# A cross network in three layers on one core: where a chunk's products, low parts, roundings and squares stand among its forty slots

## The chip, the cores and the metric

The kernel runs on 1 core of one Trainium2 chip. The metric is the device time of one execution, in microseconds. A core has TensorE (PE), VectorE (DVE), ScalarE (ACT), GpSimd (POOL) and SyncE (SP), which here only starts transfers.

## What is computed

For x of 1024 examples, 39 fields and 16 positions, three layers follow each other, each with 128 outputs:

```python
x0 = x
xk = x
for idx, s in enumerate(CIN_SIZES):          # 128, 128, 128
    fk = fields[idx]                         # 39, 128, 128
    w = weights[idx].reshape(F0, fk, s)
    out = jnp.einsum('bid,bjd,ijs->bsd', x0, xk, w) + biases[idx][None, :, None]
    outs.append(out)
    xk = out
res = jnp.concatenate(outs[1:], axis=1)
return jnp.sum(res, axis=-1)
```

The result has the outputs of layers two and three, summed over the 16 positions: 1024 x 256.

## The kernel before

**Tiling.** The 16384 columns (example and position) go in 32 chunks of 512 (CH), each of 4 blocks of 128 (BPC). Each block goes in 10 slots (NQ), a slot for four of the 39 fields (the last has three), so a chunk has 40 slots, numbered 0 to 39. Each of the engines' programs is written out by hand over chunks and slots, and extra work is hung on slot numbers by the tables of lines 57 to 81. The engines run by themselves and meet at semaphores; a slot number only says in what order an engine executes.

**Layer one** multiplies pairs of fields. For a chunk, VectorE makes six products z (`make_pairs`, L568, the multiply at L594) of 128 rows from xa and xs; from chunk 2 on the first factor is a copy in PSUM, xa_p, that ScalarE makes (`copy_form`, L443; one form for two products). Three buffers z go round. The products are split into a rounded high part zfh (ScalarE, `high_pairs`, L451) and a low part zfl (VectorE, `low_pairs`, L605, L611), and TensorE takes three matmuls per product into o0_p (`layer0`, L702, L719 to L721). A small rest of pairs (12 rows) is squared and rounded on ScalarE (`high_rest`, L434), its low part is made on GpSimd (`low_rest`, L357), and one matmul takes it (L710). The finished o0 is split into o0h (ScalarE, `split_o0`, L428) and o0l (VectorE, `split_low`, L597) after slots 33 and ahead of slot 35. In the first chunk the products go in stages of 128, 128 and 256 columns (FIRST, stages 0, 1 and 2), and in full precision (L728), as do those for chunk 1 (stage 3, made in chunk 0).

**Layer two** fills the slots. TensorE multiplies o0 of a block by the weights of a slot's four fields, in three matmuls high*high, high*low, low*high (`group`, L748, L762 to L764), into one of six PSUM banks p (RING). Groups q = 1, 3, 6 and 8 of a block are scaled by ScalarE into tm (`scale_group`, L468, L477) and summed by GpSimd (su, L385, L397); the others are multiplied and added by VectorE (`mac_group`, L614, L629), 22 instructions in a block. ScalarE scales the very first field (`scale_first`, L459). GpSimd adds both halves up to o1t, ScalarE rounds it to o1h (`high_sum`, L481), GpSimd makes o1l (`low_sum`, L365). `turns` and `ring` (L144 to L166) deal the banks out in turn: each use waits until the one six turns back is read. In the three blocks after a batch's end one bank is lent to layer three, and it is five.

**Layer three** is linear in the sum over positions, so TensorE first sums o1 against a block-diagonal xd of x and a column of ones (`g_sum`, L766, one per block at q = 1, for the block two before), ScalarE copies the result to gs (`copy_g`, L496), and for each batch of 40 blocks (BATCHES; the last has 8) 39 matmuls follow (`layer2`, L778, L789), five to a slot from slot 14 of the chunk after the batch. ScalarE's copy of the result stands at slot 22 (ACT_Y2). xd is filled by 16 small transfers a chunk from xe, a high part of x rows from ScalarE (`high_x`, L489) and a low part from GpSimd (`low_x`, L374).

**Transfers** all stand in SyncE's queue: for each chunk the x rows, then `load_pairs` (xb with the rest, then the six xs and three xa, each behind a wait for the product that reads the old ones), then the diagonal (`load_diagonal`).

**What sets the order around the change**, in the form slot: what.

```python
DVE_AHEAD = {35: 0, 37: 1}                      # products 0, 1 for the chunk after the next
DVE_PAIRS = {5: 2, 7: 3, 14: 4, 17: 5}          # products 2 to 5 for the next chunk
PE_PAIRS = {5: 0, 10: 1, 15: 2, 19: 3, 25: 4, 29: 5, 30: NT}
ACT_FORMS = {1: 1, 11: 2, 24: 0}
ACT_REST = (27, 2)                              # chunk 0, other chunks
ACT_FINE = {39: 0, 2: 1, 9: 2, 12: 3, 18: 4, 21: 5}   # high parts
DVE_FINE = {0: 0, 4: 1, 10: 2, 15: 3, 20: 4, 24: 5}   # low parts
ACT_X = (22, 12)                                # high part of the x rows
```

Of the kernel before, what the change touches and what calls it, by code (L numbers as in the profile page):

```python
# [19 lines left out]
NB = N // 128  # L20
BPC = CH // 128
# [11 lines left out]
NQ = -(-F // 4)  # L33
# [22 lines left out]

DVE_AHEAD = {35: 0, 37: 1}
DVE_PAIRS = {5: 2, 7: 3, 14: 4, 17: 5}
PE_PAIRS = {5: 0, 10: 1, 15: 2, 19: 3, 25: 4, 29: 5, 30: NT}
ACT_FORMS = {1: 1, 11: 2, 24: 0}  # L60
PE_G = 1
PE_LAYER2 = {14 + n: range(5 * n, min(5 * n + 5, F)) for n in range(8)}
DVE_FIRST = {7: ((1, 0), (1, 1), (1, 2)), 9: ((1, 3), (1, 4), (1, 5), (1, 6))}
PE_FIRST = {8: ((1, 0), (1, 1), (1, 2)), 9: ((1, 3), (1, 4), (1, 5), (1, 6))}
DVE_FIRST.update({11 + t: ((2, t),) for t in range(NZ)})
PE_FIRST.update({12 + t: ((2, t),) for t in range(NZ)})
DVE_FIRST.update({25 + t: ((3, t),) for t in range(NT)})
PE_FIRST.update({27 + t: ((3, t),) for t in range(NZ)})
ACT_REST = (27, 2)
FINE = (0, 1, 2, 3, 4, 5)  # L70
ACT_FINE = {39: 0, 2: 1, 9: 2, 12: 3, 18: 4, 21: 5}
DVE_FINE = {0: 0, 4: 1, 10: 2, 15: 3, 20: 4, 24: 5}
SPLIT_FIRST = {10: 1, 19: 2}
ACT_O0 = 3 * NQ + 3
DVE_O0 = 3 * NQ + 5
ACT_Y2 = 22
ACT_WEIGHTS = {0: (3,), 1: (4, 5, 6), 2: (7,), 3: (8, 9)}
DVE_WEIGHTS = {2: 6, 5: 9}
ACT_SUM = 5
ACT_COPY = 3  # L80
ACT_X = (22, 12)

# [89 lines left out]
def cin_kernel(nc: bass.Bass, xp, xq, xr, xt, w0, b0, w1, b1, w2, b2, out, tail):  # L172
# [4 lines left out]
    with ctx:  # L177
# [87 lines left out]
        def _(sp):  # L265
            def load_pairs(st):
# [3 lines left out]
                if c == 0:  # L270
# [8 lines left out]
                    return  # L279
                if c >= 2:  # L280
                    sp.wait_ge(zr_ready, c - 1)
                sp.dma_start(xb[:, :], xr[:, cols]).then_inc(xb_in, 16)
                for t in range(NT):
                    k = t // 2
                    sp.wait_ge(z_ready, made(st - 1, 2 * k + 1))
                    if t % 2 == 0:
                        sp.dma_start(xa[:, k, :], xq[:, k, cols]).then_inc(xa_in[k], 16)
                    sp.dma_start(xs[:, t, :], xp[:, t, cols]).then_inc(xs_in[t], 16)

            def load_rows(c):  # L290
# [59 lines left out]
        def _(pool):  # L350
# [31 lines left out]
            for b in range(NB):  # L382
# [30 lines left out]
        def _(act):  # L413
# [104 lines left out]
            for c in range(NCH):  # L518
                act.wait_ge(xn_in[c % 2], (c // 2 + 1) * 16)
                for slot in range(SLOTS):  # L520
# [5 lines left out]
                    if c == 0 and slot in ACT_WEIGHTS:  # L526
                        for k in ACT_WEIGHTS[slot]:
                            high_weights(k)
                    if c == 0 and slot == 5:
                        act.wait_ge(w0_ready, 3)  # L530
                        act.activation(w0r[:, :], w0s[0:RK, NT, :], ACT.Copy).then_inc(w0h_ready, 1)
                        for k, t in enumerate(FINE):
                            act.activation(w0fh[:, k, :], w0s[:, t, :], ACT.Copy).then_inc(w0h_ready, 1)
                    ahead = LEAD + c + 1 + (slot >= 3 * NQ)
                    if slot in ACT_FINE and LEAD + 1 < ahead <= LEAD + NCH - 1:
                        high_pairs(ahead, ACT_FINE[slot])
                    if slot in ACT_FORMS or c == 0 and slot == 34:
                        k = ACT_FORMS.get(slot, 0) if c else 0
                        form = LEAD + c + 1 + (k == 0)
                        if (c or slot == 34) and LEAD + 1 < form < LEAD + NCH:  # L540
                            copy_form(form, k)
                    if slot == ACT_REST[c > 0] and c + 1 < NCH:
# [24 lines left out]
        def _(dve):  # L567
# [85 lines left out]
            for c in range(NCH):  # L653
                dve.wait_ge(xn_in[c % 2], (c // 2 + 1) * 16)
                for slot in range(SLOTS):
                    if c == 0:
                        if slot == 13:
                            dve.wait_ge(w0h_ready, 1 + len(FINE))
# [11 lines left out]
                    elif slot in DVE_PAIRS and c + 1 < NCH:  # L670
                        make_pairs(LEAD + c + 1, DVE_PAIRS[slot])
                    if slot in DVE_AHEAD and c + 2 < NCH:
                        make_pairs(LEAD + c + 2, DVE_AHEAD[slot])
                    if c and slot in DVE_FINE and c + 1 < NCH:
                        low_pairs(LEAD + c + 1, DVE_FINE[slot])
                    if slot == DVE_O0 and c + 1 < NCH:
# [24 lines left out]
        def _(pe):  # L701
# [64 lines left out]
            def g_sum(b):  # L766

                c, k = b // BPC, b % BPC
                pe.wait_ge(o1l_ready, b + 1)
                if k == 0:  # L770
                    pe.wait_ge(xd_in[c % 2], (c // 2 + 1) * 16 * GB)
                xh, xl = (xd[:, c % 2, a, k, :, :].rearrange("p b f -> p (b f)") for a in range(2))
                dst = place("g", b, min(b + 2, NB - 1))[:, 0:GB * FX]
                pe.matmul(dst, o1h[:, :], xh, start=True, stop=False)  # L774
                pe.matmul(dst, o1h[:, :], xl, start=False, stop=False)  # L775
                pe.matmul(dst, o1l[:, :], xh, start=False, stop=True).then_inc(g_summed, 1)  # L776

# [93 lines left out]
```

## Time and profile before

| what | us |
|---|---|
| median of 3 runs | 1189.33 |
| lowest, highest | 1188.09, 1189.8 |
| the profiled execution | 1190.69 |
| its span, first to last instruction | 1188.8 |
| PE, DVE, ACT, POOL busy | 1160.3, 1029.1, 891.0, 920.3 |

The profile is one execution. An engine's busy time is the time in which at least one of its instructions runs; successive instructions of an engine overlap at their ends, so four that last 0.34 us each take 1.12 us together. A matmul's record is longer than the distance to the next one's start, and it is that distance which tells whether TensorE waited.

### The profile page before, as it was taken

Reading aid. Unit: us, or ns where it says so; the run is one execution under the profiler, and the core shown is the slowest. Engines: PE = TensorE matmul, PEld = TensorE weight load, DVE = VectorE, ACT = ScalarE, POOL = GpSimd, SP = SyncE. Lnnn points to the kernel's source line nnn. Section 1 sums busy time; section 2 is a strip of 40 time slices with the busy share of each in tenths; the row PEclk is TensorE's granted clock in tenths of the full one; section 3 lists DMA queues with packets and bytes.
Section 4 is the critical chain, followed back from the end, with each engine's and each line's share of the span. In section 5 each row is a group of like instructions: output and inputs, shape, how many; then the busy total and the mean of one; then the engine's idle time right before and its main releaser. Section 6 shows DMA issues by size and latency. Waiting matters only on the chain.

```text
span 1188.8 us, 21161 instructions
## 1 busy us (share of the span) xinstructions
PE 1160.3 (98%) x5161; PEld 941.8 (79%) x5161; DVE 1029.1 (87%) x3263; ACT 891.0 (75%) x2847; POOL 920.3 (77%) x967
## 2 busy tenths in 40 slices
PE   5899999999999999999999999999999999999997
PEld 4678888888887788888888887788888878887786
DVE  5899999999998399999999999299999999999375
ACT  4488888888887288888888888288888888887264
POOL 6478888888888288888888888278888888888365
PEclk9999999999999999999999999999999999999999
DMA  7352243333321222122333221312232332222000
GB/s 210 95 174 71 69 142 92 91 94 95 93 90 24 81 69 76 56 91 93 93 94 94 90 65 36 96 60 57 80 94 91 95 94 90 66 65 64 12 6 3
DMA packets 95391, 96.71 MB, mean 81 GB/s; under 512 B 42944, under 2 KB 56816, under 8 KB 95140
## 3 DMA queue, kind: packets, MB, share of 16 engines
q1 hardware_dynamic: 94116, 94.30, 26.2%
q10 hardware_dynamic: 1152, 1.06, 0.3%
q8 instruction: 41, 0.67, 0.2%
q14 instruction: 82, 0.67, 0.2%
HBM read 89.03 MB, written 1.05 MB: 76 GB/s over the span
## 4 chain that ended last, share of the span: by engine, by line
PE 91%; DVE 6%; issue 1%; ACT 1%; DMA 1%; SPq 0%; DVEq 0%; ACTq 0%
PE p L762 23%; PE p L764 23%; PE p L763 23%; PE p L789 5%; PE o_p L719 3%; PE o_p L720 3%; PE o_p L721 3%; DVE acc L629 3%; PE p L774 1%; PE p L775 1%; PE p L776 1%; DVE z L594 1%; DVE zfl L611 1%; DMA gs<-w 1%; PE o_p L728 1%
## 5 line engine op out<-in xcount | busy, mean ns | idle before, releaser
L629 DVE SCALAR_TENSOR_TENSOR acc<-p,xn,acc 128x128 f32<-128x128 f32 x2564 | 709.0, 343 | 106.8 <-PE p L764 106.1
L477 ACT ACTIVATE tm<-p,xn 128x128 f32<-128x128 f32 x2044 | 585.8, 377 | 132.7 <-PE p L764 124.0
L762 PE MATMUL p<-w1h,o0h 128*128 128x512 f32 (+1 forms) x1280 | 511.7, 400 | 5.7 <-DVE acc L629 2.3
L764 PE MATMUL p<-w1h,o0l 128*128 128x512 f32 (+1 forms) x1280 | 499.8, 390 | 0.0
L763 PE MATMUL p<-w1l,o0h 128*128 128x512 f32 (+1 forms) x1280 | 499.6, 390 | 0.0
L397 POOL TENSOR_TENSOR su<-su,tm 128x512 f32<-128x512 f32 x255 | 346.0, 1357 | 86.6 <-issue 30.6
L762 PEld LDWEIGHTS p<-w1h,o0h 128*128 128x128 f32 x1280 | 241.4, 189 | 64.5 <-DVE acc L629 11.6
L764 PEld LDWEIGHTS p<-w1h,o0l 128*128 128x128 f32 x1280 | 241.3, 189 | 52.6
L763 PEld LDWEIGHTS p<-w1l,o0h 128*128 128x128 f32 x1280 | 241.4, 189 | 49.6 <-issue 1.2
L385 POOL TENSOR_TENSOR su<-tm 128x512 f32<-128x512 f32 x128 | 182.4, 1425 | 102.0 <-ACT tm L477 101.8
L611 DVE TENSOR_TENSOR zfl<-z,zfh 128x512 fp32r<-128x512 f32 x180 | 145.8, 810 | 0.0
L408 POOL TENSOR_TENSOR hs<-hs,acc 128x256 f32<-128x256 f32 x127 | 113.1, 890 | 15.0 <-DVE acc L629 5.4
L594 DVE TENSOR_TENSOR z<-xa_p,xs 128x512 f32<-128x512 f32 x180 | 122.9, 683 | 0.3 <-issue 0.3
L457 ACT ACTIVATE zfh<-z 128x512 fp32r<-128x512 f32 x180 | 117.2, 651 | 0.0
L402 POOL TENSOR_TENSOR hs<-su 128x256 f32<-128x256 f32 x128 | 95.6, 747 | 10.0
L465 ACT ACTIVATE t<-p,xn 128x128 f32<-128x128 f32 x128 | 47.6, 372 | 70.8 <-PE p L764 70.6
L487 ACT ACTIVATE o1h<-o1t 128x128 fp32r<-128x128 f32 x127 | 40.9, 322 | 65.7 <-POOL o1t L410 65.6
L719 PE MATMUL o_p<-zfh,w0fh 128*128 128x512 f32 x180 | 72.4, 402 | 1.1 <-DVE zfl L611 1.1
L371 POOL TENSOR_TENSOR o1l<-o1t,o1h 128x128 fp32r<-128x128 f32 x127 | 59.7, 470 | 16.8
L720 PE MATMUL o_p<-zfh,w0fl 128*128 128x512 f32 x180 | 70.6, 392 | 0.0
L721 PE MATMUL o_p<-zfl,w0fh 128*128 128x512 f32 x180 | 70.1, 389 | 0.0
L789 PE MATMUL p<-gs,w2s 128*128 128x320 f32 x234 | 67.2, 434 | 1.7 <-ACT gs L502 1.7
(57 smaller groups left out, 856.4 us busy)
## 6 DMA issues: line engine op xcount, KB each, us to landing
xs<-xp SPq DMA_DIRECT2D x187, 256.0 KB, 4.8
xa<-xq SPq DMA_DIRECT2D x93, 256.0 KB, 4.4
xd<-xe SPq DMA_DIRECT2D x256, 20.0 KB, 2.0
xb<-xr SPq DMA_DIRECT2D x31, 152.0 KB
w2s<-w SPq DMA_DIRECT2D x1, 2496.0 KB, 9.6
xn<-xt SPq DMA_DIRECT2D x31, 78.0 KB, 1.8
gs<-w SPq DMA_DIRECT2D x9, 256.0 KB, 6.2
xs<-xp SPq DMA_DIRECT2D x1, 768.0 KB, 6.7
```

Source lines behind the costliest of these rows:

```text
L385: pool.tensor_tensor(su[:, :], tm[:, 0, :], tm[:, 1, :], ALU.add).then_inc(pool_done, 1)
L397: pool.tensor_tensor(su[:, :], su[:, :], tm[:, k, :], ALU.add).then_inc(pool_done, 1)
L408: pool.tensor_tensor(hs[:, :, :], hs[:, :, :], acc[:, b % 2, :, :], ALU.add).then_inc(pool_done, 1)
L457: act.activation(zfh[:, n % 2, :], z[:, (st * NT + t) % ZR, :], ACT.Copy).then_inc(zfh_ready, 1)
L477: mul = act.activation(tm[:, k, S * j:S * j + S], p_p[BANK["p", g]][:, S * j:S * j + S], ACT.Copy, scale=xn[:, b // BPC % 2, b % BPC, i:i ...
L594: dve.tensor_tensor(z[:, v % ZR, 0:e - a], of, xs[:, t, a:e], ALU.mult)\
L611: dve.tensor_tensor(zfl[:, n % 2, :], z[:, (st * NT + t) % ZR, :], zfh[:, n % 2, :].bitcast(f32), ALU.subtract)\
L629: dve.scalar_tensor_tensor(out=dst, in0=src, scalar=xn[:, b // BPC % 2, b % BPC, i:i + 1], in1=dst if n >= 2 else t0[:, :] if n else b1row ...
L762: pe.matmul(dst, high, wh, start=True, stop=False)
L763: pe.matmul(dst, high, wl, start=False, stop=False)
L764: pe.matmul(dst, low, wh, start=False, stop=True).then_inc(p_ready, 1)
L789: mm = pe.matmul(y2_p[:, 0:n], w2s[:, i, :], gs[:, i, 0:n], start=(i == 0), stop=(i == F - 1))
```

## The change

The tables get other slots, and ACT_FINE, DVE_FINE, DVE_AHEAD and ACT_FORMS become pairs, one for chunk 0 and one for the others. In chunk 0 all products of stage 1 are made at slot 5 (they were at 7 and 9) and multiplied after slot 9, those of stage 2 are made at slots 10 to 14 (11 to 17); w0's high parts go from slot 5 to 22 and its low parts from slot 13 to 33; the split of stage 2's o0 goes from slot 19 to 18. Layer three's pieces and the copy of their result stand one slot later. On GpSimd the low part of the rest goes from a chunk's first block to its third, and that of the x rows from the second to the fourth. SyncE issues xb after the other loads of a chunk instead of ahead of them. The last g sum waits for o1h ahead of its first matmul and for o1l ahead of its third only.

```diff
-DVE_AHEAD = {35: 0, 37: 1}
-DVE_PAIRS = {5: 2, 7: 3, 14: 4, 17: 5}
-PE_PAIRS = {5: 0, 10: 1, 15: 2, 19: 3, 25: 4, 29: 5, 30: NT}
-ACT_FORMS = {1: 1, 11: 2, 24: 0}
+DVE_AHEAD = ({37: 0, 38: 1}, {27: 0, 31: 1})
+DVE_PAIRS = {4: 2, 6: 3, 15: 4, 18: 5}
+PE_PAIRS = {4: 0, 7: 1, 15: 2, 18: 3, 26: 4, 30: 5, 31: NT}
+ACT_FORMS = ({34: (1, 0), 39: (1, 1)}, {11: (0, 2), 24: (1, 0), 36: (1, 1)})
 PE_G = 1
-PE_LAYER2 = {14 + n: range(5 * n, min(5 * n + 5, F)) for n in range(8)}
-DVE_FIRST = {7: ((1, 0), (1, 1), (1, 2)), 9: ((1, 3), (1, 4), (1, 5), (1, 6))}
-PE_FIRST = {8: ((1, 0), (1, 1), (1, 2)), 9: ((1, 3), (1, 4), (1, 5), (1, 6))}
-DVE_FIRST.update({11 + t: ((2, t),) for t in range(NZ)})
-PE_FIRST.update({12 + t: ((2, t),) for t in range(NZ)})
-DVE_FIRST.update({25 + t: ((3, t),) for t in range(NT)})
+PE_LAYER2 = {15 + n: range(5 * n, min(5 * n + 5, F)) for n in range(8)}
+DVE_FIRST = {5: tuple((1, t) for t in range(NZ)), 10: ((2, 0), (2, 1)), 11: ((2, 2),), 13: ((2, 3), (2, 4)),
+             14: ((2, 5), (2, 6))}
+PE_FIRST = {9: tuple((1, t) for t in range(NZ)), 12: ((2, 0), (2, 1)), 13: ((2, 2),), 14: ((2, 3),), 15: ((2, 4),),
+            16: ((2, 5), (2, 6))}
+DVE_FIRST.update({24 + t: ((3, t),) for t in range(NT)})
 PE_FIRST.update({27 + t: ((3, t),) for t in range(NZ)})
-ACT_REST = (27, 2)
+ACT_REST = (27, 16)
 FINE = (0, 1, 2, 3, 4, 5)
-ACT_FINE = {39: 0, 2: 1, 9: 2, 12: 3, 18: 4, 21: 5}
-DVE_FINE = {0: 0, 4: 1, 10: 2, 15: 3, 20: 4, 24: 5}
-SPLIT_FIRST = {10: 1, 19: 2}
+ACT_FINE = ({38: 0, 39: 1}, {7: 2, 9: 3, 18: 4, 22: 5, 30: 0, 37: 1})
+DVE_FINE = ({39: 0}, {2: 1, 10: 2, 13: 3, 21: 4, 25: 5, 33: 0})
+SPLIT_FIRST = {10: 1, 18: 2}
+ACT_W0, DVE_W0 = 22, 33
...
-ACT_Y2 = 22
+ACT_Y2 = 23
...
-ACT_X = (22, 12)
+ACT_X = (22, 25)
...
@@ load_pairs, SyncE
-                if c >= 2:
-                    sp.wait_ge(zr_ready, c - 1)
-                sp.dma_start(xb[:, :], xr[:, cols]).then_inc(xb_in, 16)
                 for t in range(NT):
...
                     sp.dma_start(xs[:, t, :], xp[:, t, cols]).then_inc(xs_in[t], 16)
+                if c >= 2:
+                    sp.wait_ge(zr_ready, c - 1)
+                sp.dma_start(xb[:, :], xr[:, cols]).then_inc(xb_in, 16)
@@ GpSimd, per block
-                elif b % BPC == 1 and 0 < b // BPC < NCH - 1:
+                elif b % BPC == 3 and 0 < b // BPC < NCH - 1:
                     low_x(b // BPC + 1, n + 1)
-                if b % BPC == 0 and 0 < b // BPC < NCH - 1:
+                if b % BPC == 2 and 0 < b // BPC < NCH - 1:
                     low_rest(b // BPC + 1, n + 1)
@@ ScalarE, VectorE, per slot
-                    if c == 0 and slot == 5:
+                    if c == 0 and slot == ACT_W0:
                         act.wait_ge(w0_ready, 3)
...
-                        if slot == 13:
+                        if slot == DVE_W0:
                             dve.wait_ge(w0h_ready, 1 + len(FINE))
@@ g_sum, TensorE
-                pe.wait_ge(o1l_ready, b + 1)
+                if b < NB - 1:
+                    pe.wait_ge(o1l_ready, b + 1)
+                else:
+                    pe.wait_ge(o1h_ready, NB)
...
                 pe.matmul(dst, o1h[:, :], xl, start=False, stop=False)
+                if b == NB - 1:
+                    pe.wait_ge(o1l_ready, NB)
                 pe.matmul(dst, o1l[:, :], xh, start=False, stop=True).then_inc(g_summed, 1)
```

## Rows read from the trace of the kernel before

**Rows 1.** Busy time by stretch: slots 10 to 19, slots 20 to 33, a steady chunk.

```profile
core 0: us, PE busy (x) PEld busy (x) DVE busy (x) ACT busy (x) POOL busy (x), PEclk, DMA share, GB/s
29.19:44.18 14.99, 12.27 (x44) 9.11 (x45) 10.99 (x35) 5.50 (x19) 4.42 (x5) 0.89 0.51 162
44.18:61.48 17.30, 16.46 (x62) 11.06 (x63) 15.09 (x38) 8.78 (x28) 11.00 (x12) 1.00 0.21 64
495.46:529.08 33.62, 33.62 (x152) 27.70 (x151) 31.75 (x102) 27.81 (x90) 28.75 (x31) 1.00 0.27 84
```

**Rows 2.** Waits by line over the whole execution: us, times, longest us.

```profile
PEld p L762 <- DVE acc L629: 11.6, 34, 1.3
PEld p L789 <- ACT gs L502: 3.0, 3, 1.1
PEld o_p L719 <- DVE zfl L611: 1.9, 2, 1.0
```

**Rows 3.** TensorE's instructions at slot 2 of a chunk: start, us, engine, line.

```profile
528.65 0.31 PE L775 MATMUL p<-xd,o1h 128*128 128x320 f32 x1
528.79 0.31 PE L776 MATMUL p<-xd,o1l 128*128 128x320 f32 x1
529.08 0.50 PE L762 MATMUL p<-w1h,o0h 128*128 128x512 f32 x1
529.42 0.39 PE L763 MATMUL p<-w1l,o0h 128*128 128x512 f32 x1
529.65 0.40 PE L764 MATMUL p<-w1h,o0l 128*128 128x512 f32 x1
```

**Rows 4.** VectorE's instructions over the same chunk change, slots 34 to 0.

```profile
523.98 1.13 DVE L629 SCALAR_TENSOR_TENSOR acc<-p,xn,acc 128x128 f32<-128x128 f32 x4 [0.28 <-PE p L764]
525.02 0.68 DVE L594 TENSOR_TENSOR z<-xa_p,xs 128x512 f32<-128x512 f32 x1
525.62 0.74 DVE L601 SCALAR_TENSOR_TENSOR o0l<-o_p,bias,o0h 128x512 fp32r<-128x512 f32 x1
526.28 1.12 DVE L629 SCALAR_TENSOR_TENSOR acc<-p,xn,acc 128x128 f32<-128x128 f32 x4
527.31 0.69 DVE L594 TENSOR_TENSOR z<-xa_p,xs 128x512 f32<-128x512 f32 x1
527.91 1.90 DVE L629 SCALAR_TENSOR_TENSOR acc<-p,xn,acc 128x128 f32<-128x128 f32 x7
529.71 1.11 DVE L611 TENSOR_TENSOR zfl<-z,zfh 128x512 fp32r<-128x512 f32 x1
```

**Rows 5.** Costliest groups: low and high parts of the products, count, busy, mean ns.

```profile
L611 DVE TENSOR_TENSOR zfl<-z,zfh 128x512 fp32r<-128x512 f32 x180 | 145.8, 810 | 0.0
L457 ACT ACTIVATE zfh<-z 128x512 fp32r<-128x512 f32 x180 | 117.2, 651 | 0.0
```

**Rows 6.** ScalarE, one group of a steady chunk.

```profile
525.44 1.14 ACT L477 ACTIVATE tm<-p,xn 128x128 f32<-128x128 f32 x4 [0.18 <-PE p L764]
```

**Rows 7.** GpSimd and VectorE ahead of the longest low part, in chunk 11.

```profile
440.46 1.29 POOL L385 TENSOR_TENSOR su<-tm 128x512 f32<-128x512 f32 x1
440.56 1.73 DVE L611 TENSOR_TENSOR zfl<-z,zfh 128x512 fp32r<-128x512 f32 x1
```

**Rows 8.** Chunk 0, slots 11 to 20: VectorE, GpSimd and the two matmuls that waited.

```profile
31.86 0.76 DVE L594 TENSOR_TENSOR z<-xa,xs 128x256 f32<-128x256 f32 x2
...
34.11 1.29 DVE L660 TENSOR_TENSOR w0fl<-w0s,w0fh 128x128 fp32r<-128x128 f32 x6
...
35.53 1.31 POOL L385 TENSOR_TENSOR su<-tm 128x512 f32<-128x512 f32 x1 [5.80 <-ACT tm L477]
35.74 1.97 DVE L594 TENSOR_TENSOR z<-xa,xs 128x256 f32<-128x256 f32 x2
...
37.17 0.70 PE L728 MATMUL o_p<-z,w0s 128*128 128x256 f32 x2 [1.85 <-DVE z L594]
...
44.18 0.47 PE L762 MATMUL p<-w1h,o0h 128*128 128x512 f32 x1 [0.88 <-ACT o0h L432]
```

**Rows 9.** The last g sum, its first matmul.

```profile
1178.26 0.41 PE L774 MATMUL p<-xd,o1h 128*128 128x320 f32 x1 [2.75 <-DVE o1l L691]
```

More of the change, by code:

```diff
@@ L533, in _ @@
                             act.activation(w0fh[:, k, :], w0s[:, t, :], ACT.Copy).then_inc(w0h_ready, 1)
[L534 to L541, printed above, removed]
+                    if slot in ACT_FINE[c > 0]:
+                        t = ACT_FINE[c > 0][slot]
+                        ahead = c + 1 + (t < 2)
+                        if ahead < NCH:
+                            high_pairs(LEAD + ahead, t)
+                    if slot in ACT_FORMS[c > 0]:
+                        ahead, k = ACT_FORMS[c > 0][slot]
+                        if c + 1 + ahead < NCH:
+                            copy_form(LEAD + c + 1 + ahead, k)
                     if slot == ACT_REST[c > 0] and c + 1 < NCH:
@@ L671, in _ @@
                         make_pairs(LEAD + c + 1, DVE_PAIRS[slot])
[L672 to L675, printed above, removed]
+                    if slot in DVE_AHEAD[c > 0] and c + 2 < NCH:
+                        make_pairs(LEAD + c + 2, DVE_AHEAD[c > 0][slot])
+                    if slot in DVE_FINE[c > 0]:
+                        t = DVE_FINE[c > 0][slot]
+                        ahead = c + 1 + (t < 1)
+                        if ahead < NCH:
+                            low_pairs(LEAD + ahead, t)
                     if slot == DVE_O0 and c + 1 < NCH:
```

## The prediction

> **What bounds the kernel now.** I read the busy times by stretch first, then the waits, then single instructions around a chunk's start, and last chunk 0. In a steady chunk TensorE works 33.62 us out of 33.62, while VectorE is busy 31.75, ScalarE 27.81 and GpSimd 28.75 of them [rows 1]. TensorE is therefore the bound, and moving other engines' work can give only what TensorE now loses to waits. Those losses are small and regular. The waits of its weight loads name four kinds: 34 waits for VectorE's multiply-adds (11.6 us), 3 of layer three for ScalarE's copy of the g sums (3.0 us), 2 of layer one for a low part (1.9 us) [rows 2], and those of chunk 0.
>
> The regular one stands at slot 2 of each chunk. Matmuls of 512 columns start 0.23 us apart (529.42, 529.65) and those of 320 columns 0.14 or 0.15 (528.65, 528.79), but here the next starts 0.29 after 528.79, and its follower 0.34 after it: 0.15 + 0.10 = 0.25 us lost [rows 3]. A gap costs about 0.1 us beyond itself, as the first matmul behind it lasts 0.50 instead of 0.40. Chunks 2 to 30 have it, 29 in all, some 7.2 us; chunk 1 has about 0.5; 11.6 - 7.2 - 0.5 leaves 3.9 us for four longer waits in the blocks just after a batch end, where the ring has five banks.
>
> Why slot 2: its bank was read last by slot 37 of the chunk before. VectorE executes product 0, the low part of o0 and the group of slot 35, then product 1 and the group of slot 37 in one unbroken row from 523.98 on, and the seven multiply-adds from 527.91 include slot 37's four and slot 0's three [rows 4]. The four end at about 529.0, TensorE goes on at 529.08. VectorE is late only there.
>
> **The change, by blocks of ten slots.** Four multiply-adds take 1.04 us of VectorE (523.98 to 525.02), seven 1.80, a product 0.60, the low part of o0 0.66 [rows 4], a low part of a product 0.60 to 1.03 (mean 0.81 long, [rows 5]; I take 0.75). A block has 22 multiply-adds, 5.7 us. Before, VectorE's four blocks have 2 products and 2 low parts, 2 and 2, 0 and 2, 2 and the o0 part: 8.4, 8.4, 7.2, 7.6 us. TensorE's blocks (ten slots and g 7.3 us, 0.69 for each product's three matmuls, 0.24 the rest) are 8.0, 9.3, 8.6, 7.5. So VectorE is over by 0.1 in block 3 and by 0.4 in block 0, next to each other, with up to 1.4 spare elsewhere. After, VectorE has 7.9 (2 products, 1 low part), 8.4, 7.8, 7.7 and TensorE 8.6, 8.6, 8.0, 8.2. No block is over.
>
> By slots, from the start of slot 0: group s can be read some 0.87 us after its first matmul starts. Working the after order through, VectorE ends slot 32 at 29.95, the low part moved to slot 33 at 30.7, slot 34 at 31.75, o0's low part at 32.4, slot 35 at 33.45, slot 37 at 34.5. TensorE wants slot 35's bank at slot 1 of the next chunk, 34.16, and slot 37's at slot 2, 35.30. The slack is **0.7 and 0.8 us** where it was negative. At every other bank it is over 1 us, and each low part is ready 2 us or more before its matmuls. So I cost the chunk starts at minus 7.2 us (29 x 0.25; bounds 0 and 7.2) and chunk 1's at minus 0.5 (bounds 0 and 0.5). In the blocks after a batch end slot 4 waits for slot 0; its multiply-adds now come ahead of the first low part of the chunk and end 1.3 us before TensorE needs them: minus 3.9 (bounds 0 and 3.9).
>
> Low part 3 moves from slot 15 to 13, its matmuls from 19 to 18: five slots of lead instead of four. The two waits for it (1.9 us) arise when the low part lasts 1.73 us beside a GpSimd sum that began 0.1 us earlier [rows 7]; another slot is 0.7 us, and VectorE is less late: minus 1.6 (bounds 0 and 1.9).
>
> Layer three's first piece goes from slot 14 to 15, 0.7 us on, and ScalarE has the squares of the rest, the copy of xn and a high part no longer ahead of its copy of g at slot 13. The wait costs between nothing and 3.0 us for three; I take minus 2.5 [rows 2]. The pieces then end one slot later, and so does the y2 copy (22 to 23); its bank is free for two blocks yet.
>
> ScalarE: its 27.81 us a chunk [rows 1] hold twelve operations of a high part's 0.65 us [rows 5] or so (six high parts, three forms, two squares, o0h) and a short copy of xn; the rest is 4.9 us a block, mostly its four groups of 1.14 [rows 6]. After the change its block 3 gets two high parts, a form and o0h, 4.9 + 2.6 = 7.5 us against TensorE's 8.2; blocks 0 to 2 have 6.2, 7.5 and 6.6 against 8.6, 8.6, 8.0. By slots I get o0h done at 31.3, with VectorE ready for it at 31.75, and group 38 done 1.1 us before its bank is wanted: nothing, with 0.4 us to spare at the tightest place. GpSimd's 28.75 us only move by two blocks: the rest's low part (1.3 us) to block 2, nine slots before its matmul, and that of xn to block 3. Behind the latter SyncE's 16 small loads of the diagonal start twenty slots later and still land some fifteen slots before slot 21 of the next chunk; the next xn and the pair loads queued behind them start about two slots later, 20 slots ahead of their first reader. xb, now last in its chunk's loads, is no longer what these wait behind; it is read in slot 16 of the next chunk. All this is costed at nothing, and 0.3 us a chunk (9 us) if one of these covers were gone.
>
> **Chunk 0.** Slots 10 to 19 take 14.99 us with TensorE busy 12.27 at a granted clock of 0.89; slots 20 to 33 take 17.30 with 16.46 [rows 1]. The 2.7 us idle of the first are two waits: 1.85 for product 2 of stage 2, 0.88 for ScalarE's split of o0 at slot 20 [rows 8]. Product 2 was late because w0's low parts run ahead of it at slot 13 (34.11 to 35.74, 1.6 us); they go to slot 33, where VectorE has no group of its own and TensorE is at long full-precision matmuls. The split moves to slot 18, with two slots of TensorE work to cover it. That is minus 2.6 (bounds 0 and 3.0). Slots 20 to 33 lose 0.84 to late products, now a slot earlier: minus 0.8 (bounds 0 and 0.8; ScalarE gets w0's seven high parts at slot 22, where it too waits for TensorE). Ahead of slot 10 it goes the other way: all seven products of stage 1 come at slot 5, and the first two of stage 2 (0.76 us, [rows 8]) ahead of the o0 part for which slot 10 waits; plus 0.3 (bounds minus 0.8 and plus 1.5). Sum minus 3.1, bounds plus 1.5 and minus 4.6.
>
> These products, and the low parts of every chunk, have both inputs in SBUF. The pair from 35.74 lasts 1.97 us, where 31.86 has 0.76: the first ends just after GpSimd's sum of 35.53 to 36.84 does [rows 8]. The Trainium skill (SBUF — State Buffer, Who interferes with whom) has this as an exclusive lock between VectorE with two SBUF inputs and GpSimd's reads, where the later one blocks fully. Rows 8 agree with it, rows 4 and 7 show less than a full block; what it would do at slot 33 is in rival (b).
>
> **Tail.** The last g sum waits for o1h alone. It starts after o1l now [rows 9]; its first two matmuls, 0.15 us each, would be done by then: minus 0.3 (bounds 0 and 0.5).
>
> **Sum.** -7.2 - 0.5 - 3.9 - 1.6 - 2.5 - 3.1 - 0.3 = -19.1 us. The profiled execution took 1190.69 (span 1188.8), so 1171.6; the median of the runs is 1.36 lower, so **1170.2**. With every bound at its best, -21.6, it is 1167.7, and the lowest of the runs shown lies 1.2 below their median: 1166.5.
>
> **Rivals.** (a) *VectorE's lateness moves, it does not go.* My slack of 0.7 at slot 35's bank is some 2% of a chunk that VectorE fills to 94%; if it is used up, each chunk loses its 0.25 again at slot 1 or 2. For: [rows 1]. Against: block by block no excess. 1170.2 + 7.2 = 1177.4. (b) *A collision at slot 33.* If a GpSimd sum begins just ahead of the moved low part in every chunk, that part lasts 1.73 us as at 440.56 [rows 7], 0.9 over mine; less the slack of 0.7, plus the gap's 0.1, that is 0.3 us a chunk: 1179. If it waits for a whole sum of 1.29, it takes 1.9 of VectorE's time, 1.15 over mine: 0.55 a chunk, 1186. The second is the Trainium skill's full block (the same page and section). For: in every chunk one low part lasts 1.1 us beside GpSimd [rows 4]. Against: that is a partial meeting, and in block 3 the sum waits for ScalarE's slot 33, which comes later than VectorE's. (c) *Slower: ScalarE's full fourth block makes o0h late.* VectorE's o0 part then waits with slots 35 and 37 queued behind it, and TensorE at slots 1 and 2. It costs 29 us for each microsecond beyond 0.4 + 0.7; the gains are eaten at 0.66 us, so from an o0h 1.7 us later than I reckon the kernel is slower; at 1.8 it takes 1193. Against: its block 3 has 0.7 us spare, the chunk 5.8 [rows 1]. (d) *The waits are a fixed cost* of a chunk's change, laid on VectorE by chance; then only chunk 0, layer three's, the low part's and the tail's waits give, -7.5 us: 1182; the unbroken VectorE row [rows 4] speaks against it.
>
> **Numbers.** Forecast 0.58, (a) 0.22, (b) 0.06 (0.02 of it at 1186), (c) 0.05, (d) 0.04, no change by several of these together 0.05. A measurement of this kernel can tell 0.2%, 2.4 us. Faster 0.90, same 0.05, slower 0.05. The range 1166.5 to 1179 holds the forecast with its bounds, and (a).
>
> **What would show it.** A chunk's period of 33.4 us instead of 33.64; no wait of L762 for the multiply-adds at slot 2; none of L789 for gs and of L719 for zfl; VectorE with short idle times in every block; slots 10 to 19 of chunk 0 below 12.6 us. A period that stays, or a wait of o0l for o0h in each chunk, would prove me wrong.

## The result, and the profile after

The kernel after takes 1173.9 us (median of 4 runs, 1173.67 to 1177.98), the kernel before 1188.93 beside it (1188.09 to 1189.8). The ratio is 0.9882 with a 95% interval of 0.9859 to 0.9904: faster by 1.0 to 1.4%. The forecast was 1170.2 in a range of 1166.5 to 1179. The profiled execution of after took 1173.75, its span is 1172.0, against 1190.69 and 1188.8.

Where the 16.8 us between the two spans lie is read from the starts of the slots' first matmuls in the two traces (L762, which is L767 now):

| stretch | before | after | difference | forecast |
|---|---|---|---|---|
| first instruction to slot 0 | 14.34 | 14.17 | -0.2 | 0 |
| chunk 0, slots 0 to 9 | 14.85 | 17.00 | **+2.15** | +0.3 |
| slots 10 to 19 | 14.99 | 13.03 | -2.0 | -2.6 |
| slots 20 to 33 | 17.30 | 17.42 | **+0.1** | -0.8 |
| slot 34 to the start of chunk 2 | 38.05 | 37.50 | -0.55 | -0.5 |
| chunk 2 to the last slot | 1074.85 | 1060.36 | **-14.5** | -15.2 |
| last slot to the end | 14.40 | 12.48 | -1.9 | -0.3 |

First the steady part. The stretches of the trace of after, chunk 0's three and a steady chunk's 33.42 us (where the engine columns are PE, PEld, DVE, ACT and POOL, then granted clock, DMA share and GB/s):

```profile
14.17:31.17 17.00, 11.94 (x45) 8.97 (x45) 14.77 (x37) 8.30 (x25) 11.87 (x10) 0.94 0.62 165
31.17:44.20 13.03, 12.60 (x45) 9.65 (x45) 7.64 (x26) 5.23 (x19) 3.72 (x5) 0.82 0.59 191
44.20:61.60 17.40, 16.11 (x61) 11.19 (x62) 14.99 (x45) 11.35 (x41) 12.26 (x13) 1.00 0.45 144
495.74:529.16 33.42, 33.42 (x153) 27.73 (x151) 32.77 (x102) 27.88 (x89) 28.97 (x31) 1.00 0.29 87
100.00:1100.00 1000.00, 1000.00 (x4480) 823.72 (x4480) 934.90 (x2875) 795.77 (x2536) 825.23 (x855) 1.00 0.27 82
```

From 100 to 1100 us TensorE is busy for 1000.00 of 1000.00. The period, from one chunk's slot 0 to the next, is 33.41 instead of 33.64. That is 6.0 us in the 26 ordinary chunks from chunk 2 to 30. Two of them (11 and 26) had 0.8 us more each, for the wait for a low part. The three chunks with layer three's pieces (10, 20 and 30) went from 56.6 to 54.4 each, 6.8 us together. VectorE is busy 32.77 of 33.42, where it had 31.75 of 33.62 [rows 1], and no longer late. The chunk change of after, TensorE's row at slot 2 and VectorE's from the low part of o0 (slot 35) to slot 0:

```profile
522.58 0.31 PE L783 MATMUL p<-xd,o1h 128*128 128x320 f32 x1
522.73 0.31 PE L786 MATMUL p<-xd,o1l 128*128 128x320 f32 x1
522.88 0.39 PE L767 MATMUL p<-w1h,o0h 128*128 128x512 f32 x1
523.11 0.39 PE L768 MATMUL p<-w1l,o0h 128*128 128x512 f32 x1
```

```profile
519.19 0.74 DVE L603 SCALAR_TENSOR_TENSOR o0l<-o_p,bias,o0h 128x512 fp32r<-128x512 f32 x1
519.85 2.93 DVE L631 SCALAR_TENSOR_TENSOR acc<-p,xn,acc 128x128 f32<-128x128 f32 x11
522.69 0.35 DVE L631 SCALAR_TENSOR_TENSOR acc<-p,xn,b1row 128x128 f32<-128x128 f32 x1
```

The third matmul of g and slot 2's first are 0.15 apart now (522.73, 522.88), where [rows 3] has 0.29 and a slow one behind it. The eleven multiply-adds from 519.85 are those of slots 35, 37 and 39 in one row, 0.26 each. The first four, slot 35's, are done at 520.96 and TensorE wants that bank at slot 1 (521.74); slot 37's at 522.00, wanted at 522.88. The slack is 0.77 and 0.88 us; the prediction had worked out 0.7 and 0.8.

Four of the waits of after by line (us in total, times, longest). The first three belong to chunk 0 and what runs ahead of it; the fourth replaces the 11.6 us of [rows 2]. Those of layer three's first pieces for gs and of layer one for zfl are gone:

```profile
PE o_p L733 <- DVE z L596: 9.4, 4, 5.4
PE p L767 <- issue: 3.8, 2, 3.3
PE o_p L715 <- DVE w0r L664: 1.3, 1, 1.3
PEld p L767 <- DVE acc L631: 0.5, 2, 0.2
```

Then chunk 0. VectorE, ScalarE and TensorE of after around slot 10:

```profile
22.28 3.75 DVE L596 TENSOR_TENSOR z<-xa,xs 128x128 f32<-128x128 f32 x6
...
25.95 1.34 DVE L581 TENSOR_TENSOR gs<-gs 12x128 f32<-12x128 f32 x1
...
27.23 2.91 DVE L631 SCALAR_TENSOR_TENSOR acc<-p,xn,acc 128x128 f32<-128x128 f32 x11
...
27.87 0.37 ACT L433 ACTIVATE o0h<-o_p,bias 128x128 fp32r<-128x128 f32 x1 [3.71 <-PE o_p L733]
30.07 0.73 DVE L596 TENSOR_TENSOR z<-xa,xs 128x256 f32<-128x256 f32 x2
...
30.73 0.33 DVE L603 SCALAR_TENSOR_TENSOR o0l<-o_p,bias,o0h 128x128 fp32r<-128x128 f32 x1
...
31.17 0.76 PE L767 MATMUL p<-w1h,o0h 128*128 128x512 f32 x1 [3.33 <-issue]
...
59.57 1.29 DVE L662 TENSOR_TENSOR w0fl<-w0s,w0fh 128x128 fp32r<-128x128 f32 x6
...
60.89 0.28 DVE L664 TENSOR_TENSOR w0r<-w0s,w0r 12x128 fp32r<-12x128 f32 x1
61.32 0.47 PE L715 MATMUL o_p<-zr,w0r 76*128 76x512 f32 x1 [1.29 <-DVE w0r L664]
```

The seven products of stage 1 at slot 5 last 5 us, from 22.28 to 27.29; at slots 7 and 9, in the kernel before, they take 3.2. Behind them VectorE has the multiply-adds of slots 5, 7 and 9 still to do, eleven of them, and then two products of stage 2. The last input of slot 10, o0l, is worked at 30.73, though o0h was there at 28.24. TensorE stands for 3.33 us, which the profile puts down to "issue", although it is VectorE that it waits for (e6 shows this); VectorE itself was never idle. Further on, the rest's matmul of slot 33 (L715) waits 1.29 us for w0r, whose low part was moved to slot 33 with the six of w0, behind them.

### The profile page after: what moved, and what is told of

Its sections match the earlier page's. It is cut to its first block, busy times and chain, and to the rows that moved or that the text cites. A ratio compares the mean times of both kernels' runs of the same rounds, so it can differ in the third digit from the quotient of the medians.

```text
span 1172.0 us, 21190 instructions
## 1 busy us (share of the span) xinstructions
PE 1149.4 (98%) x5161; PEld 942.1 (80%) x5161; DVE 1057.7 (90%) x3263; ACT 893.6 (76%) x2847; POOL 931.8 (80%) x967
## 4 chain that ended last, share of the span: by engine, by line
PE 97%; DVE 1%; DMA 1%; issue 1%; SPq 0%; ACT 0%; DVEq 0%
PE p L767 25%; PE p L768 25%; PE p L769 25%; PE p L799 5%; PE o_p L724 4%; PE o_p L725 4%; PE o_p L726 4%; PE p L786 2%; PE p L782 2%; PE p L783 2%; PE o_p L733 1%; DMA gs<-w 1%; PE o_p L715 1%; DVE acc L631 0%; PE p L827 0%
## 5 line engine op out<-in xcount | busy, mean ns | idle before, releaser
L767 PE MATMUL p<-w1h,o0h 128*128 128x512 f32 (+1 forms) x1280 | 508.1, 397 | 5.3 <-issue 3.8
L767 PEld LDWEIGHTS p<-w1h,o0h 128*128 128x128 f32 x1280 | 241.4, 189 | 55.9 <-issue 5.6
L386 POOL TENSOR_TENSOR su<-tm 128x512 f32<-128x512 f32 x128 | 167.1, 1306 | 40.6 <-ACT tm L478 40.5
L613 DVE TENSOR_TENSOR zfl<-z,zfh 128x512 fp32r<-128x512 f32 x180 | 169.9, 944 | 0.0
L403 POOL TENSOR_TENSOR hs<-su 128x256 f32<-128x256 f32 x128 | 114.0, 891 | 10.0
L409 POOL TENSOR_TENSOR hs<-hs,acc 128x256 f32<-128x256 f32 x127 | 95.2, 749 | 14.6 <-DVE acc L631 4.9
L411 POOL TENSOR_TENSOR o1t<-hs 128x128 f32<-128x128 f32 x127 | 78.1, 615 | 10.0
L372 POOL TENSOR_TENSOR o1l<-o1t,o1h 128x128 fp32r<-128x128 f32 x127 | 67.4, 530 | 17.4 <-ACT o1h L488 0.7
L466 ACT ACTIVATE t<-p,xn 128x128 f32<-128x128 f32 x128 | 50.0, 391 | 30.6 <-PE p L769 30.5
```

Source lines behind the costliest of these rows:

```text
L386: pool.tensor_tensor(su[:, :], tm[:, 0, :], tm[:, 1, :], ALU.add).then_inc(pool_done, 1)
L613: dve.tensor_tensor(zfl[:, n % 2, :], z[:, (st * NT + t) % ZR, :], zfh[:, n % 2, :].bitcast(f32), ALU.subtract)\
L767: pe.matmul(dst, high, wh, start=True, stop=False)
```

## The experiments

Times of chunk 2 to the last slot, and of chunk 0 from its slot 0, are read as in the table above. Ratios are against the kernel before on the same chip.

| kernel | slot 0 to 10 | 10 to 20 | 20 to 34 | chunk 2 to last slot |
|---|---|---|---|---|
| before | 14.85 | 14.99 | 17.30 | 1074.85 |
| after | 17.00 | 13.03 | 17.42 | 1060.36 |
| e1 | 14.86 | 14.94 | 17.28 | 1060.36 |
| e2 | 14.85 | 14.98 | 17.30 | 1066.15 |
| e3 | 17.00 | 12.32 | 17.43 | 1065.46 |
| e4 | 17.01 | 13.79 | 17.45 | 1086.76 |
| e5 | 17.00 | 12.60 | 17.45 | 1061.79 |
| e6 | 16.33 | 12.36 | 17.44 | 1060.36 |
| e7 | 16.99 | 13.26 | 15.91 | 1060.35 |
| e8 | 14.85 | 12.51 | 15.91 | 1060.35 |
| e9 | 14.84 | 12.42 | 15.91 | 1060.35 |
| e10 | 15.32 | 10.88 | 15.91 | 1060.35 |
| e11 | 16.99 | 12.80 | 17.44 | 1061.49 |
| e12 | 16.99 | 12.60 | 17.44 | 1060.65 |

Slots 10 to 19 of after, e3, e4, e5, e7, e11 and e12 have the same code and take 12.32 to 13.79 us. The longer they take, the lower is the mean granted clock over them, from 0.87 in e3 to 0.78 in e4. So a change of less than 1.5 us there is read from the waits, not from this column. Slot 34 to chunk 2 differs too: 37.50 us in after and e6, but 37.82 to 37.85 in e5, e7, e8, e9 and e10 with the same code, where e5's trace has waits of layer one for low parts in chunk 1 again (0.6 us). So chunk 1's gain is 0.2 us as often as the 0.55 of the table above.

e3, e4, e5, e6, e7, e11 and e12 are single executions, so they are compared by the stretches of their traces and not by their times.

**e1: chunk 0's old order in the kernel after.**

```diff
-DVE_FIRST = {5: tuple((1, t) for t in range(NZ)), 10: ((2, 0), (2, 1)), ...
+DVE_FIRST = {7: ((1, 0), (1, 1), (1, 2)), 9: ((1, 3), (1, 4), (1, 5), (1, 6))}
...
-SPLIT_FIRST = {10: 1, 18: 2}
-ACT_W0, DVE_W0 = 22, 33
+SPLIT_FIRST = {10: 1, 19: 2}
+ACT_W0, DVE_W0 = 5, 13
```

> The kernel after the change with chunk 0's order put back (products of stages 1 to 3, w0's high and low parts, the second split); all other chunks as changed. Theory: in the trace of after, chunk 0 gained next to nothing, as slot 10 starts at 31.17 instead of 29.19 and the rest's matmul waits 1.3 us for w0r; so this kernel has the gain of the other chunks whole: slot 10 near 29.2, slot 20 near 44.2, no wait at slot 2 of any later chunk, a time within 1 us of after (1174). Rival: chunk 0's order gave its 3 us and the other chunks gave less; then this is 3 us slower than after.

Ratio 0.9877 (0.986 to 0.9893), as good as after's 0.9882; median 1176.47 against 1190.47 on its chip, 14.0 us less where after has 15.0. Chunk 0 is as before in all three stretches, chunk 2 to the last slot as after to a hundredth. Its time is 2.6 us above after's and not within 1; its profiled tail takes 15.18 us instead of 12.48, which e9 explains. The new order of chunk 0 as a whole is worth nothing that can be measured, and all of the gain comes from the other chunks.

**e2: two products alone.** The kernel before, with

```diff
-DVE_AHEAD = {35: 0, 37: 1}
+DVE_AHEAD = ({35: 0, 37: 1}, {27: 0, 31: 1})
...
```

> The kernel before with one edit: products 0 and 1 for the chunk after the next go from slots 35 and 37 to 27 and 31 on VectorE, in all chunks but the first. Theory (lateness by slots: two products and o0's low part stand within slots 35 to 37): the 0.25 us at slot 2 goes, and most of the 3.9 us behind the batch ends; 8 to 11 us faster than before, about 1178 to 1181. Rival (lateness by blocks: block 0 with two products and two low parts is what is over): the wait stays or moves to slots 5 to 12, 0 to 3 us faster.

Ratio 0.9929 (0.9912 to 0.9946), 8.4 us at 1190; chunk 2 to the end takes 8.7 less. Waits of e2 (L762, L789 and L719 are the lines of [rows 2]):

```profile
PEld p L762 <- DVE acc L629: 3.3, 6, 0.8
PEld p L789 <- ACT gs L502: 3.0, 3, 1.1
PEld o_p L719 <- DVE zfl L611: 2.3, 2, 1.2
```

The 34 waits for the multiply-adds are six, none of them at slot 2 from chunk 2 on, and the period is 33.39. The lateness was one of slots 35 to 37, as the theory had it, and two entries of a table remove it. Three of the six stand at slot 4 behind a batch's end, 0.8 us each. These, layer three's and the low part's waits need the rest of the change.

**e3 and e4: filling the slack.** The kernel after with o0's low part computed once or twice more, into a spare tile, ahead of the real one.

```diff
 def split_low(st):
     dve.wait_ge(o0h_ready, st + 1)
+    if c >= 2:
+        for k in range(1):                    # 2 in e4
...
+            dve.scalar_tensor_tensor(out=spare[:, :], in0=o0_p[:, :], scalar=bias[:, 0:1],
+                                     in1=o0h[:, c % 2, :].bitcast(f32), op0=ALU.add, op1=ALU.subtract)
```

> After, with o0's low part computed once more into a spare tile ahead of the real one at slot 35 (0.66 us of VectorE in 30 chunks, output unchanged). In the trace of after slot 35's bank is read 0.77 us and slot 37's 0.88 us before TensorE wants it. Theory (VectorE's lateness is the only cause of the waits at a chunk's start and what is under the slack is free): no wait returns, 0 to 3 us more than after. Rival (VectorE is so full that any addition is paid): 30 x 0.66 = 20 us more.

> The same with two spare copies, 1.32 us, 0.55 and 0.44 over the two slacks. Theory: the wait returns at slots 1 and 2 of each chunk, about 0.55 us and 0.1 for the gap, 30 times: 17 to 23 us more than after, period 34.0 instead of 33.4. Rival (the waits at slot 2 are a fixed cost that the change took away by other means): nothing more than after.

One more costs 5.1 us over chunk 2 to the last slot (1065.46 - 1060.36), for 20 us of work: more than the 0 to 3 expected, far from 20. It is not spread evenly: 19 of the 30 chunks pay 0.08 us or less, eight pay 0.24 to 0.35, and the three with layer three's pieces 0.6 to 0.9. Two cost 26.4, or 0.88 a chunk, more than the 17 to 23 expected. The waits of e3 and of e4, and where e4's TensorE stands at a chunk's slot 0:

```profile
PEld p L776 <- DVE acc L640: 10.9, 34, 0.7
```

```profile
PEld p L776 <- issue: 23.1, 36, 3.5
PEld p L776 <- DVE acc L640: 16.8, 35, 0.7
```

```profile
236.81 0.74 DVE L612 SCALAR_TENSOR_TENSOR o0l<-o_p,bias,o0h 128x512 fp32r<-128x512 f32 x1
237.04 0.34 PE L778 MATMUL p<-w1h,o0l 128*128 128x384 f32 x1
237.65 0.48 PE L776 MATMUL p<-w1h,o0h 128*128 128x512 f32 x1 [0.27 <-issue]
```

In e3 the wait is at slot 1 (28 of the 34), where the bank of slot 35 is wanted: the tighter of the two places, and not slot 2, where it was before the change. In e4 a second one stands at slot 0 (237.04 to 237.65, where 0.17 is the distance): TensorE waits for o0l itself, which the whole chunk needs and which ends at 237.55. My working had only the two banks. So VectorE's lateness is shown to be the cause of the chunk starts' waits, and the slack there is about one operation of 0.6 us wide.

**e5 and e12: what cured layer three's wait.** e5 puts the pieces back to slots 14 to 21 and the copy to 22. e12 puts back what the change moved on the other engines, and leaves the pieces at 15.

```diff
-PE_LAYER2 = {15 + n: ...                      # e5
-ACT_Y2 = 23
+PE_LAYER2 = {14 + n: ...
+ACT_Y2 = 22
-ACT_REST = (27, 16)                           # e12, with low_x and low_rest in their
-ACT_X = (22, 25)                              # old blocks and xb ahead of the loads
+ACT_REST = (27, 2)
+ACT_X = (22, 12)
```

> After, with layer three's pieces back at slots 14 to 21 and the copy of their result at 22. Two products moved alone left the three waits of the first piece as they were (3.0 us). Theory (the piece stands one slot too early for ScalarE's copy of g): 0.8 us each, 2.5 us more than after in chunks 10, 20 and 30. Rival (it was ScalarE's load ahead of the copy at slot 13, which the other moves took away): below 0.3 us each.

> After, with the squares of the rest back at ScalarE's slot 2 and the rounding of the x rows at 12, their low parts back in GpSimd's first and second block of a chunk, and SyncE's xb ahead of a chunk's loads; VectorE's and TensorE's tables as in after. Theory (this part cured only what layer three's slot did not: with the slot alone put back 1.4 us of the 3.0 returned): 0 to 2 us more than after over chunks 2 to 31, which take 1060.4 there, none of it at slot 2 of a chunk. Rival (VectorE's slack depends on where GpSimd's sums run, so this part is needed at every chunk): 5 us or more.

The waits of the first piece's weight load in e5, and in e12:

```profile
PEld p L799 <- ACT gs L503: 1.9, 3, 0.6
```

```profile
PEld p L799 <- ACT gs L503: 0.5, 3, 0.2
```

Before, it was 3.0 us for three [rows 2]. The slot is worth 1.4 us of the kernel's time (1061.79 - 1060.36), between the theory's 2.5 and the rival's 0.9, so both had a part. That the remaining 1.1 us of waiting (3.0 - 1.9) went by the lighter ScalarE ahead of slot 13 is likely and not shown singly; with the squares and the x rows back there, and the pieces at 15, 0.5 us of waiting returns. e12 as a whole loses only 0.3 us (1060.65), all of it in chunk 2: the squares, the roundings of the x rows and the order of SyncE's loads are nearly free, and not what gave the gain.

**e6 and e7: the two faults of chunk 0 singly.**

```diff
-for st, t in DVE_FIRST.get(slot, ()):         # e6: split_low first, then the products
-    make_pairs(st, t)
 if slot in SPLIT_FIRST:
     split_low(SPLIT_FIRST[slot])
+for st, t in DVE_FIRST.get(slot, ()):
+    make_pairs(st, t)
...
-ACT_W0, DVE_W0 = 22, 33                       # e7
+ACT_W0, DVE_W0, DVE_W0R = 22, 33, 30
...
+if slot == DVE_W0R:                           # w0's rest, taken out of slot 33
+    dve.wait_ge(w0h_ready, 1)
     dve.tensor_tensor(w0r[RH:RH + REST, :], w0s[RH:RH + REST, NT, :], ...
```

> After, with the low part of stage 1's o0 computed ahead of the two products of stage 2 at slot 10 of chunk 0. In after o0h is ready at 28.2, VectorE ends its eleven multiply-adds at 30.1, then takes two products (0.7) and the low part (0.33). Theory (slot 10 waits for VectorE's queue, of which the two products are 0.7 us): slot 10 starts 0.6 to 0.7 us earlier, near 30.5. Rival (SyncE's or the issue's doing, as the wait is listed under issue): slot 10 stays.

> After, with the low part of w0's rest (0.28 us) at slot 30 of chunk 0 instead of behind the six w0 low parts at slot 33. Theory: the rest's matmul of slot 33 no longer waits 1.29 us for it; slots 20 to 33 take 16.0 instead of 17.4 us, the whole 1.3 to 1.4 less. Rival (VectorE's 1.3 us of w0 low parts then hold back slot 34 or 35): half or less of it stays.

e6: slots 0 to 9 take 16.33 instead of 17.00, 0.67 less, as the two products last. e7: slots 20 to 33 take 15.91 instead of 17.42, 1.5 less, of which 1.29 is the wait and 0.1 the slow matmul behind it. Both theories hold. The whole time (1173.6 and 1174.04) doesn't show it: the tails of these two executions take 14.15 and 13.81 us instead of 12.48, for the reason that e9 gives.

**e8: chunk 0 mixed.** Stage 1's products as before the change, e6 and e7, the rest as after.

```diff
-DVE_FIRST = {5: tuple((1, t) for t in range(NZ)), 10: ...
+DVE_FIRST = {7: ((1, 0), (1, 1), (1, 2)), 9: ((1, 3), (1, 4), (1, 5), (1, 6)), 10: ...
```

> After, with stage 1's products as before the change (three at slot 7, four at slot 9), the low part of o0 first at slot 10 and w0's rest at slot 30; stage 2's new order and all else as after. Theory (the products of stage 1 at slot 5 put eleven multiply-adds ahead of the low part of o0; the stage 2 part of the new order is worth 2 us, the w0 rest 1.3): slot 10 near 29.2, slots 10 to 19 about 13.0, slots 20 to 33 about 16.0, 3 to 4 us faster than after. Rival (GpSimd's sums block the products wherever they stand, and the clock takes the rest): slot 10 near 30.5 or later and less than 2 us in all.

Ratio 0.9838 (0.982 to 0.9856), median 1171.57: better than both kernels. Against after it is 5 us by the two ratios, whose intervals just don't overlap (0.9856, 0.9859), 3.5 us by the medians (18.56 less than before on its chip, where after has 15.03) and 4.2 us by the three stretches of chunk 0. The three stretches of chunk 0:

```profile
14.16:29.01 14.85, 12.42 (x44) 9.22 (x45) 11.97 (x36) 8.32 (x25) 11.71 (x10) 1.00 0.72 191
29.01:41.52 12.51, 12.07 (x45) 9.20 (x45) 8.61 (x28) 5.24 (x19) 3.56 (x4) 0.86 0.66 201
41.52:57.43 15.91, 15.91 (x61) 11.28 (x62) 14.52 (x42) 10.20 (x37) 11.99 (x12) 1.00 0.47 148
```

Slots 20 to 33 have no idle time left. With slots 0 to 9 as before (14.85), slots 10 to 19 give 2.5 us and slots 20 to 33 1.4. So the order of chunk 0 was right in two parts and wrong in two, and they cancelled.

**e9 and e10: holding TensorE's clock.** e8 with spare matmuls into a bank that nobody reads, where TensorE stands idle.

```diff
+fill(9, o0_p[:, :])                           # e9
 g_sum(NB - 1)
+fill(2, o0_p[:, :])
...
 for st, t in PE_FIRST.get(slot, ()):          # e10, as well
+    if slot == 9:
+        fill(2, place("p", 10, 1)[:, :])
     layer0(st, t)
+if slot == 9:
+    fill(3, place("p", 10, 1)[:, :])
```

> The kernel of e8 with spare matmuls of 512 columns, written to the free bank o0_p, where TensorE waits at the end: nine ahead of the last g sum, two behind it. In nine profiles the 78 last matmuls take 4.6 to 7.1 us, with a mean granted clock of 0.78 to 1.00 over the tail. Theory (the engine's idle 2.3 us ahead of them lets the clock fall in some executions and not in others, which is most of the 4 us by which runs of one kernel differ): with the gap filled they take 4.6 in every profile, the kernel is 1 to 1.5 us faster than e8 and its runs lie closer. Rival (the level at the end is unrelated to that gap): 4.6 to 7.1 as before, no gain.

> The kernel of e9 with spare matmuls in chunk 0 too, two ahead of each matmul of stage 1's last four products and three behind them, into the bank that slot 10 overwrites. In e8 TensorE is mostly idle from 25.3 to 29.0 and slots 10 to 12 then run partly at 0.43 us a matmul instead of 0.23. Theory: the clock stays up, slots 10 to 12 take 2.1 instead of 3.1 us; 0.5 to 1.5 us faster than e9. Rival (the spare matmuls stand in the way of stage 1's own): slot 10 starts later by as much.

e9 has ratio 0.9826 (0.9811 to 0.9841), e10 0.9821 (0.9804 to 0.9837); the steps from e8 to e9 to e10 lie within the intervals. What the traces show is plain, though. The 78 last matmuls (by line, with their shape; count, busy, mean ns) in before, e5 (the longest, above the 7.1 of the expectation), e8, and e9:

```profile
L817 PE MATMUL p<-w2s,gs 128*64 128x128 f32 x78 | 6.2, 335 | 0.5 <-ACT gs L502 0.5
```

```profile
L827 PE MATMUL p<-w2s,gs 128*64 128x128 f32 x78 | 7.4, 375 | 0.5 <-ACT gs L503 0.5
```

```profile
L829 PE MATMUL p<-w2s,gs 128*64 128x128 f32 x78 | 5.9, 322 | 0.5 <-ACT gs L503 0.5
```

```profile
L835 PE MATMUL p<-w2s,gs 128*64 128x128 f32 x78 | 4.6, 274 | 0.1
```

Filled, they take 4.6 us in both profiles and the runs lie within 2.0 us (e9) and 1.1 us (e10), where e8's lie within 4.1. The granted clock over the whole execution is 0.999 or 1.000 in all eight runs of e9 and e10. In e8 it is 1.000 in the shortest run (span 1166.8) and 0.996 or 0.997 in the other three (1169.5 to 1170.9). In after they happened to take 4.6 too, at a granted clock of 1.00 over the tail, in e5 with the same tail 7.4 at 0.78. In e10 slots 10 to 19 take 10.88 us instead of 12.51; slots 0 to 9 take 0.5 more, by which the spare matmuls stand in the way. e10, at 1168.58, has the lowest median of all, but it can't be told from e9.

**e11: ScalarE's fourth block.** After, with o0h computed once more ahead of the real one.

```diff
 act.wait_ge(z_used, used(st, NT))
+if c >= 2:
...
+    act.activation(spare[:, :], o0_p[:, :], ACT.Identity, bias=bias[:, 0:1]).then_inc(spared, 1)
```

> The kernel after with o0h computed once more into a spare tile ahead of the real one at slot 33, 0.6 to 0.7 us of ScalarE in chunks 1 to 30. It prices rival (c) of the prediction. In after o0h ends 0.19 us before VectorE takes it up, and slot 35's bank is read 0.77 us before TensorE wants it. Theory (slack 0.2 + 0.77 in a row): o0l waits some 0.45 us for o0h in each chunk, but TensorE hardly does; 0 to 4 us more than after. Rival (ScalarE's fourth block is at its limit, each microsecond is paid): 20 us more.

```profile
DVE o0l L609 <- ACT o0h L439: 10.4, 26, 1.8
```

VectorE now waits 0.3 us in most chunks for o0h, and TensorE loses 1.1 us in all (1061.49), in four of the 30 chunks. Rival (c) of the prediction, the one on the slower side, would have needed more than these 0.7 us of ScalarE's time in each chunk.

## Why the prediction was right or wrong

*The bound and the waits' cause* held: TensorE without a gap from 100 to 1100 us, the period 33.41 where I had said 33.4, the waits at slot 2, of layer three's first piece and of layer one's low part gone. One of the signs that I named failed: slots 10 to 19 of chunk 0 were to take below 12.6 us and took 13.03, at a granted clock of 0.82. e2 shows that the row of slots 35 to 37 was the cause of most, and e3 and e4 that putting work back there brings the wait back.

*Chunks 2 to 31* were forecast at -7.2 - 3.9 - 1.6 - 2.5 = -15.2 and measured at -14.5. The gain of an ordinary chunk was 0.23 and not 0.25, the low part's wait was worth its 1.6, and the three chunks with layer three's pieces gave 6.8 where the terms make 7.2 (3 x 0.25, 3.9 and 2.5); how their 6.8 divides between the four longer waits and layer three's was not taken apart further than e2 and e5 do. The slack at slots 35 and 37 came out within 0.1 us of the forecast. Missing from the working was that slot 0 waits for o0l; e4 found it. VectorE's block 0 after the change is 7.65 us by the prediction's own terms (5.7 + 1.2 + 0.75) and not 7.9, which changes nothing that rests on it. The range held the forecast's bounds on the fast side only; with all of them at their worst the kernel would have been 1.5 us slower than before.

*GpSimd's and SyncE's moves* at nothing: e12 says 0.3 us. *ScalarE's block 3* at nothing: e11 says so, with room. (Rival (c)'s 1193 at 1.8 us has the gap's 0.1 a chunk in it, which its 0.66 has not.)

*The collision of rival (b)* did occur, but not at slot 33. The low parts of the products went from a mean of 810 ns [rows 5] to 944:

```profile
L613 DVE TENSOR_TENSOR zfl<-z,zfh 128x512 fp32r<-128x512 f32 x180 | 169.9, 944 | 0.0
```

In most steady chunks those of products 3 and 5 (slots 13 and 25) last 1.23 and 1.45 us, those of slots 33 and 10 0.68; TensorE has no wait at any of them. What decides is where the low part begins against GpSimd's instruction:

```profile
430.40 1.86 POOL L398 TENSOR_TENSOR su<-su,tm 128x512 f32<-128x512 f32 x1 [0.74 <-ACT tm L478]
430.43 0.68 DVE L613 TENSOR_TENSOR zfl<-z,zfh 128x512 fp32r<-128x512 f32 x1
442.85 1.29 POOL L386 TENSOR_TENSOR su<-tm 128x512 f32<-128x512 f32 x1
443.24 1.45 DVE L613 TENSOR_TENSOR zfl<-z,zfh 128x512 fp32r<-128x512 f32 x1
```

The low part from 443.24 ends at 444.69, 0.55 us after the GpSimd sum that had begun before it (444.14). That is no chance: of the 180 low parts in each trace, 86 before and 98 after last longer than 0.72 us, and every one ends 0.54 to 0.56 us after the GpSimd instruction that it began in. So nearly all of a low part's 0.68 us comes behind the whole of the other. The prediction read rows 4 and 7 as less than a full block, and that reading was wrong: the low part of [rows 7] ends at 442.29, again 0.54 after the sum (441.75); of the sum's 1.29 and its own 0.68 us it lacks only the 0.10 that had passed of the sum and 0.14. At 430.40 it is GpSimd's sum that is held up, 1.86 us instead of 1.30, though it began 0.03 us earlier. In chunk 0 the product of the rest from 25.95 lasts 1.34 us instead of 0.27 and ends at 27.29, 0.14 us after the second of GpSimd's two sums. The Trainium skill (SBUF — State Buffer, Who interferes with whom) says that the later of two such instructions waits for the whole of the earlier. The rows agree, but for some starts 0.02 to 0.08 us apart as at 430.40, where the one that is shown second was not held up.

*Chunk 0* is the step that failed: minus 3.1 and minus 0.5 for chunk 1 forecast, minus 0.4 for all up to chunk 2 measured. Two terms of the sum were mis-sized. "Plus 0.3" for the products ahead of slot 10 was plus 2.15. I had costed the two products of stage 2 and let TensorE's readiness, not VectorE's queue, set the low part's time; but the seven products at slot 5 took 5.0 us beside GpSimd's sums, 1.8 more than at slots 7 and 9, and all three groups of multiply-adds then stood ahead of the low part. The upper bound that I gave, plus 1.5, was too low as well. Of the 2.15 the order within slot 10 is 0.67 (e6), the rest the products at slot 5 (e8, where slots 0 to 9 are back at 14.85). "Minus 0.8" for slots 20 to 33 was plus 0.1: the step said that at slot 33 VectorE has no group of its own, and overlooked that w0's rest, made last there, is read by TensorE in the same slot. That wait is 1.3 us, its price 1.5 (e7). Without it the term is minus 1.4, more than forecast.

*The tail* at minus 0.3: the third matmul of the last g sum starts 3.91 us after the last slot's group (1163.38 - 1159.47) instead of 4.28 (1178.66 - 1174.38), minus 0.4, and the 78 last matmuls start 0.3 us earlier by the same measure. The other 1.7 us of the tail (4.6 instead of 6.2 us for these 78) are the clock's in this one execution, which a repeat of the same tail (e5) did not have. The median of the runs moved by 15.0 us, less than the 16.9 of the profiled executions, and that is the figure to hold against the 19.1 forecast: 4 too much, of which chunks 0 and 1 are 3.2 and the steady chunks 0.7.

## What to carry to other kernels

When one engine is full and the others are at 90%, look for the slot where the second engine is late, not for its mean load: three operations bunched within three slots cost 0.25 us in each of 29 chunks, and moving two of them gave 8.7 of 14.5 us. Where work is moved, list who reads each of its results and who stands behind it in its own queue; the two losses of chunk 0 were one of each kind. Measure the slack of a finished schedule by adding one operation at its tightest place; if that is nearly free and the second is not, you know how far it is from the edge.

## What the hardware showed that was not expected

The level of TensorE's clock after a short idle stretch differs between executions of the same code. After 2.3 us of waiting for VectorE at the end, the 78 last matmuls took 4.6 to 7.4 us in the ten traces of kernels with the same tail (after, e1, e3 to e8, e11 and e12). With the wait filled by spare matmuls they took 4.6 in both profiles, and the spread of the runs shrank from 4.1 us to 2.0 and 1.1. After mostly idle 25.3 to 29.0 us in chunk 0 of e8, matmuls of 512 columns started 0.43 us apart from 30.4 us on (the lower of the two levels, 1.2 GHz); in e10, with the idle time filled, 0.23 through slots 10 to 12. A wait that the profile puts down to "issue" can be one for an engine that has worked without a pause, as at slot 10 of chunk 0 and at slot 0 in e4.
